# Windowed attention of a four-layer convolution kernel: blocks of 128 queries, scores of four heads issued together, one ring for scores and probabilities

## The diff under test

The list is made by blocks instead of by pairs of heads. One step `s` issues the scores of all four heads for one half of the keys, into both slots (four banks), and VectorE empties them in two steps, `e0` (heads 0 and 1) and `e1` (heads 2 and 3). Two such steps, s(2Q) and s(2Q + 1), make a block. Within a block the list of an engine is now: scores of the first half; `sum` of block q - 2; exp of head 4q - 4; e0; turn of head 4q - 5; norm of q - 3; exp of 4q - 3; e1; turn of 4q - 4; the first of the steps x, k or v, q; the first half of the values of q - 2 (`pva`); proj in even blocks; scores of the second half; exp of 4q - 2; e0; turn of 4q - 3; exp of 4q - 1; e1; the second of x, k or v, q; the second half of the values (`pvb`) with the turned reciprocals; turn of 4q - 2; res in even blocks. The two heads 4q - 5 and 4q - 4 are turned one directly behind the other.

`Tb` and `Pb` (4 buffers each) become one ring `TP` of 8: the exponential overwrites its scores. The exponential no longer waits for transposes; the evacuation of the first half waits for the transposes eight heads back. The slots, the `PTp` banks, the buffers `PT` and the loads and stores are as before.

```diff
-    for s in range(512 + 8):
...
+    for q in range(256 + 4):
+        blk, wi, wj, t = q // 64, q // 8 % 8, q // 2 % 4, q % 2
...
+                more = make(18 * blk + 2 * wi + wj + 2)[2 * t:2 * t + 2]
...
+        at("s", 2 * q, 512)
+        at("sum", q - 2, 256)
+        at("exp", 4 * q - 4, 1024)
+        at("e0", 2 * q, 512)
+        at("turn", 4 * q - 5, 1024)
+        at("norm", q - 3, 256)
+        at("exp", 4 * q - 3, 1024)
+        at("e1", 2 * q, 512)
+        at("turn", 4 * q - 4, 1024)
+        order += more[:1]
+        at("pva", q - 2, 256)
+        if q >= 4 and q % 2 == 0:
+            at("proj", q // 2 - 2, 128)
+        at("s", 2 * q + 1, 512)
+        at("exp", 4 * q - 2, 1024)
+        at("e0", 2 * q + 1, 512)
+        at("turn", 4 * q - 3, 1024)
+        at("exp", 4 * q - 1, 1024)
+        at("e1", 2 * q + 1, 512)
+        order += more[1:]
+        at("pvb", q - 2, 256)
+        at("turn", 4 * q - 2, 1024)
+        if q >= 4 and q % 2 == 0:
+            at("res", q // 2 - 2, 128)
...
-        Tb, Pb, PT = ph.bufs(4, "T", 1024), ph.bufs(4, "P", 1024), ph.bufs(8, "PT", 8, 128)
-        mx, nm = ph.buf("mx", 4, 4), ph.buf("nm", 4, 2)
+        TP, PT = ph.bufs(8, "T", 1024), ph.bufs(8, "PT", 8, 128)
+        mx, nm = ph.buf("mx", 4, 2, 4), ph.buf("nm", 4, 4)
...
+                    elif kind in ("e0", "e1") and x % 2:
+                        Q, h = x // 2, 2 * int(kind[1])
+                        pl.wait_ge(sl_dve, ended(kind, x))
+                        if Q >= 4:
+                            pl.wait_ge(e_done, 4 * Q - 14 + h)
...
-                        p = take(kind, x)
+                        p = [take("e0", x), take("e1", x)]
                         kp = Kp[(g0 + 2 * o) // 2 % (NO // 2)]
-                        for i in range(2):
-                            h = 2 * (x % 2) + i
+                        for h in range(4):
                             hp = slice(32 * h, 32 * h + 32)
...
+                            t = nc.tensor.matmul(p[h // 2][:, h % 2, :].rearrange("p (a b) -> p a b", a=2),
+                                                 Qb[qo % NO][hp, wj, :], kp[hp, :, wj * 128:wj * 128 + 256],
+                                                 start=True, stop=True)
+                            if h % 2:
+                                t.then_inc(sl_mm, 1)
...
+                        values(x, range(4))
+                    elif kind == "pvb":
+                        values(x, range(4, 8)).then_inc(pv_mm, 1)
                         pe.wait_ge(rb_done, x + 1)
...
-                        act.wait_ge(pt_mm, 2 * (x - 3))
                         act.wait_ge(rb_done, Q - 3)
-                        nc.scalar.activation(Pb[x % 4], Tb[x % 4], ACT.Exp, bias=nm[:, p % 4, x % 2:x % 2 + 1], scale=-1.0,
+                        nc.scalar.activation(TP[x % 8], TP[x % 8], ACT.Exp, bias=nm[:, Q % 4, x % 4:x % 4 + 1], scale=-1.0,
...
-                        v.wait_ge(e_done, 2 * x - 2)
-                        v.wait_ge(nm_done, x - 3)
+                        v.wait_ge(nm_done, 2 * Q - 6)
                         for i in range(2):
-                            h = 2 * (x % 2) + i
+                            h = 2 * int(kind[1]) + i
+                            if o == 0:
+                                v.wait_ge(pt_mm, 2 * (4 * Q + h - 7))
                             t = nc.vector.tensor_tensor_reduce(
```

More of the change, by code:

```diff
@@ L165, in l0_order @@
     order += [k for o in range(4) for k in make(o)]
-    for s in range(512 + 8):
-        if s < 512:
-            blk, wi, wj, i = s // 128, s // 16 % 8, s // 4 % 4, s % 4
-            if wi < 7 and s % 16 == 4:
+    for q in range(256 + 4):
+        blk, wi, wj, t = q // 64, q // 8 % 8, q // 2 % 4, q % 2
+        more = []
+        if q < 256:
+            if wi < 7 and q % 8 == 2:
                 order += [("load", 18 * blk + 2 * wi + 4 + o) for o in (0, 1)]
-            if wi == 6 and s % 16 == 15 and blk < 3:
+            if wi == 6 and q % 8 == 7 and blk < 3:
@@ L172, in l0_order @@
                 order += [("load", 18 * blk + 18 + o) for o in range(4)]
[L173 to L185, removed]
@@ L202, in l0_order, with at @@
[L202 to L207, removed]
+                more = make(18 * blk + 18 + wj)[2 * t:2 * t + 2]
+        def at(kind, x, n, per=1):
+            if 0 <= x < n * per:
+                order.append((kind, x))
+        at("s", 2 * q, 512)
+        at("sum", q - 2, 256)
+        at("exp", 4 * q - 4, 1024)
+        at("e0", 2 * q, 512)
@@ L215, in layer0 @@
     for kind, x in order:
-        if kind in ("k", "v", "q", "s0", "s1"):
-            sl_no[kind, x] = len(sl_end)
+        for key in [("e0", x), ("e1", x)] if kind == "s" else [(kind, x)] if kind in ("k", "v", "q") else []:
+            sl_no[key] = len(sl_end)
             by = "a" if kind in "kq" else "v"
@@ L318, in take, with values @@
                     return slot[no % 2]
+                def values(x, part):
+                    g0, wj = octs(x), x // 2 % 4
+                    for g in part:
+                        v = Vb[(g0 + g // 2) % NO]
+                        for h in range(4):
+                            t = nc.tensor.matmul(Ob[x % 2][32 * h:32 * h + 32, 0:128], v[:, wj + g % 2, 32 * h:32 * h + 32],
+                                                 PT[(4 * x + h) % 8][:, g, :], start=(g == 0), stop=(g == 7))
+                    return t
                 pe.wait_ge(w_ld, 80)
@@ L345, in _ @@
                         t.then_inc(sl_mm, 1)
-                    elif kind in ("s0", "s1"):
-                        Q, o = x // 2, int(kind[1])
+                    elif kind == "s":
+                        Q, o = x // 2, x % 2
                         g0, wj, t_ = octs(Q), Q // 2 % 4, Q % 2
@@ L365, in _ @@
                                 c = (4 * g4 + g) * 128
-                                t = nc.tensor.transpose(PTp[g4][:, g * 128:(g + 1) * 128], Pb[x % 4][:, c:c + 128], d["ident"])
+                                t = nc.tensor.transpose(PTp[g4][:, g * 128:(g + 1) * 128], TP[x % 8][:, c:c + 128], d["ident"])
                             t.then_inc(pt_mm, 1)
-                    elif kind == "pv":
-                        g0, wj = octs(x), x // 2 % 4
-                        pe.wait_ge(sl_dve, max(ended("v", g0 + i) for i in range(4)))
+                    elif kind == "pva":
+                        pe.wait_ge(sl_dve, max(ended("v", octs(x) + i) for i in range(4)))
                         pe.wait_ge(b_ok, 1)
@@ L402, in _ @@
                         if x >= NO:
[L403 removed]
+                            act.wait_ge(sl_mm, sl_no["e1", 16 * last_row(x - NO) + 15] + 1)
                         if kind == "k":
```

40 lines of the change are left out of this document (10 added, 30 removed).

## The program it belongs to

```python
xp = jnp.pad(x, ((0, 0), (8, 8), (8, 8), (0, 0)), mode='reflect')
# w: 2 x 8 x 8 windows of 32 x 32 pixels, one every 16 pixels; center: the inner 16 x 16 of each
q = (center @ Wq.T + bq)   # 256 queries a window, 4 heads of 32
k, v = kv @ Wk.T + bk, kv @ Wv.T + bv   # 1024 keys and values a window
attn = jnp.einsum('bhqd,bhkd->bhqk', q, k) * 32 ** -0.5
attn = softmax(attn + bias[:, start:start + 256, :][None])   # relative positions
out = jnp.einsum('bhqk,bhkd->bhqd', attn, v)
return out.transpose(0, 2, 1, 3).reshape(-1, 256, 128) @ Wp.T + bp
```

## The kernel as it stood

| | us |
|---|---|
| median of 3 runs | 17439.1 |
| lowest and highest run | 17406.28, 17441.4 |
| span of the profiled execution | 17434.3 |
| attention stage in it | 76 to 3097 |

### One profiled run, no edit

The page is one execution under the profiler, slowest core; times in us unless marked ns, Lnnn a source line. Parts: engine busy times, 40 slices in busy tenths (PEclk is TensorE's granted clock), DMA queues, the critical chain, the costliest instruction groups (busy, mean ns, idle before and its releaser), DMA issues. The chain is left out here.

```text
span 17434.3 us, 303249 instructions
## 1 busy us (share of the span) xinstructions
PE 14999.7 (86%) x109786; PEld 10888.3 (62%) x109786; DVE 15172.8 (87%) x19332; ACT 14292.4 (82%) x28231; POOL 11441.1 (66%) x7881
## 2 busy tenths in 40 slices
PE   8999999997349788888888888888888888888888
PEld 5666666673113566666676676666666666666664
DVE  6777777347989899999999999999999999999995
ACT  5666666334545899999999999999999999999998
POOL 1111111000110799999999999999999999999998
PEclk9999999888679999999999999999999999999999
DMA  1000000112224333333333433333333333334336
GB/s 64 12 16 16 12 16 12 62 38 64 68 59 160 138 122 122 116 120 120 124 133 134 134 131 127 133 125 122 122 118 120 120 126 131 134 134 133 128 125 243
DMA packets 810527, 1801.57 MB, mean 103 GB/s; under 512 B 201328, under 2 KB 432208, under 8 KB 803280
## 3 DMA queue, kind: packets, MB, share of 16 engines
q1 hardware_dynamic: 809040, 1782.17, 30.4%
HBM read 1505.11 MB, written 276.82 MB: 102 GB/s over the span
## 5 line engine op out<-in xcount | busy, mean ns | idle before, releaser
L1832 DVE TENSOR_TENSOR_SCAN sc_h<-ps,sc_dBu 128x512 f32<-128x512 f32 x8192 | 9441.6, 1203 | 419.1 <-ACT ps L1699 396.4
L1803 POOL TENSOR_TENSOR sc_dBu<-sc_du,sc_Bb 128x2048 f32<-128x2048 f32 x2048 | 9310.9, 4546 | 9.0 <-DMA sc_Bb<-BD 7.6
L1699 ACT ACTIVATE ps<-sc_de,sc_A 128x512 f32<-128x512 f32 x8192 | 5920.5, 772 | 205.9 <-DVE sc_h L1832 195.6
L1666 PE MATMUL ps<-base,sc_h 128*128 128x128 f32 x32768 | 4637.4, 281 | 1493.9 <-DVE sc_h L1832 645.9
L1764 ACT ACTIVATE sc_hs<-ps,sc_CT 128x256 f32<-128x256 f32 x12288 | 5176.7, 553 | 154.9 <-PE ps L1666 115.3
L1666 PEld LDWEIGHTS ps<-base,sc_h 128*128 128x128 f32 x32768 | 3585.2, 142 | 2576.6 <-DVE sc_h L1832 2242.3
L1678 PE MATMUL ps<-base,sc_hs 128*128 128x128 f32 x32768 | 4344.7, 276 | 0.9 <-ACT sc_Yd L1771 0.4
L1678 PEld LDWEIGHTS ps<-base,sc_hs 128*128 128x128 f32 x32768 | 3704.4, 142 | 602.9 <-issue 496.2
L449 DVE CUSTOM_DVE_ANT_0 l_T<-ps,l_rel 128x512 f32<-128x512 f32 x2048 | 1329.0, 686 | 840.8 <-PE ps L357 840.8
L302 POOL TENSOR_SCALAR l_nm<-l_mx 128x1 f32<-128x1 f32 x1024 | 270.7, 279 | 2531.7 <-DVE l_mx L449 2531.7
L416 ACT ACTIVATE l_P<-l_T,l_nm 128x1024 f32<-128x1024 f32 x1024 | 1176.8, 1149 | 319.4 <-POOL l_nm L302 319.4
(11 more groups left out here) (252 smaller groups left out, 14651.6 us busy)
## 6 DMA issues: line engine op xcount, KB each, us to landing
sc_Bb<-BD SPq DMA_DIRECT2D x2048, 512.0 KB, 6.2
sc_u<-U SPq DMA_DIRECT2D x256, 512.0 KB, 4.6
Y<-sc_Yt SPq DMA_DIRECT2D x256, 512.0 KB, 3.3
U<-cv_u SPq DMA_DIRECT2D x32, 2048.0 KB, 13.1
sc_Yt<-Y SPq DMA_DIRECT2D x128, 512.0 KB, 8.6
gt_y<-Y SPq DMA_DIRECT2D x128, 512.0 KB, 8.6
l_raw<-in_x SPq DMA_DIRECT2D x72, 288.0 KB, 4.3
st_x<-in_x SPq DMA_DIRECT2D x8, 2048.0 KB, 15.6
```

What stands on the lines that cost most here:

```text
L1666: t = nc.tensor.transpose(hT[g][:, j, h * 128:(h + 1) * 128], h_[:, h, k * 128:(k + 1) * 128], d["ident"])
L1699: nc.scalar.activation(dA[q % 3], de[n % 2][:, h, s0 * SL:(s0 + 1) * SL], ACT.Exp, scale=par[pno(n) % 2][3][:, h, m:m + 1]).then_inc(ex_do ...
L1803: nc.gpsimd.tensor_tensor(dBu[x % 3], du[n % 2][:, :, s0 * SL:(s0 + 1) * SL].unsqueeze(1).broadcast_to([128, 2, 2, SL]), Bb[x % NBB].unsqu ...
L1832: nc.vector.tensor_tensor_scan(hr[P % 3][:, x % 2, h, ::step], dA[(2 * x + h) % 3][:, ::step], dBu[P % 3][:, x % 2, h, ::step], 0.0, ALU.m ...
```

## Forecast, written ahead of the run

TensorE was taken to bound the attention stage. A timetable of the new block with its waits gave 84.9 us per eight-block row and 2733 us for 3011, a gain of 278: 17161 us, range 17030 to 17390.

## On the chip

The kernel now needs 1.4% less time.

| | us |
|---|---|
| before, median of 4 runs beside it | 17440.25 (17406.28 to 17445.51) |
| after, median of 4 runs | 17185.76 (17180.37 to 17190.35) |
| ratio, with its 95% interval | 0.9859 (0.9847 to 0.987) |
| forecast, range | 17161, 17030 to 17390 |

The kernel became 254 us faster, 1.4%; the forecast said 278. The time lies 25 us above the forecast.

What follows compares the result with a forecast made beforehand.

Steps and rivals of the forecast that it cites:

- e0: VectorE's emptying of heads 0 and 1's scores: 1.18 to 2.41 us in the first half, holding its bank copy.
- The quad: TensorE's scores of four heads: four row groups run at once, 1.07 us, where two pairs in turn would take 2.12.
- rival 1: TensorE's scores: four heads run as two pairs, +412 us, 17573 us, slower than before; chance 0.06.
- Rival 2: TensorE's scores: row groups share something, four heads cost between one and two pairs, 17315 to 17430 us; chance 0.10.
- The turned pair: Two heads transposed back to back in the first half: TensorE waits 0.45 us for ScalarE and 0.3 for VectorE.
- The residual (b): VectorE's two residual rows (0.5 us) still run when the next evacuation could start: 0.1 us in an even block.
- k, q and v (a): Projections on TensorE: k and q each wait 0.45 us for a slot (1.6 and 1.4 in all); v none, 1.13.
- rival 4: Attention stage: the waits are hidden and TensorE's 9.4 us a block decide, 16850 us, half of it 17000; chance 0.08.
- The statistics (c): VectorE's row statistics (1.29 us, once in 8 blocks) delay the evacuation and the first half: 1.2 us.
- The ring (d): Exponentials overwriting the scores on ScalarE, same instruction and size: nothing gained; VectorE's new wait is hidden by a copy.
- The exponential (e): ScalarE's exponential for the second of the heads turned together, needed at 2.40 us, ends about 1.3, 1.1 to spare.
- Rival 3: TensorE's granted clock falls behind the new waits: one fall a block costs 392 us, 17553 us; chance 0.08.

Runs made afterwards that it cites:

- the last version: Kernel after with k and q behind the values, v between the turned heads, norm earlier, and two heads' second-bank copies on ScalarE: 17005.63 us, ratio 0.9759.

## Review

### Why the prediction was right, and where it was off

**The quad.** 1.07 us was forecast and measured, and the kernel with two pairs in turn lost what rival 1 had said, within 5 us. That it came so near is partly luck: plain blocks lost 1.98 us where rival 1 had 1.6, blocks with k, with v and q or with the statistics only 1.2 to 1.5. That kernel also shows that the forecast rested on this one number: with 2.25 for 1.07 the change is slower than before.

**Rival 2** falls by the same row: four matmuls of 1.05 us in 1.07 are a factor of 3.9. The Trainium skill's 3.07 (TensorE: Matmul & The Clock Gate, "Measured speedup vs the span model"), from which a quad of 1.37 had been estimated, is not what these four show. Why that figure is lower was not tried.

**The turned pair.** Waits of 0.45 and 0.3 were forecast; 0.33 for ScalarE and, in a plain block, 0.25 for VectorE stand in the waits. In points of time, counted from the quad at 1547.22, the second head starts at 2.49 for 2.40, the weights of its second half load at 3.14 for 3.15, and it is through at 3.73 for 3.74: ScalarE lets it go 0.1 later than worked out, and that comes off the wait for VectorE, whose copy sets the end. The odd first half is 4.73 for 4.75. The experiment that moved the copy to ScalarE took the second wait away, as it should if e0 on VectorE was its cause.

**The second half** was forecast at 4.36 and is 4.45. The mis-sized term is the step from VectorE's last accumulator row to the next quad: 0.05 taken, 0.15 measured (1556.89 to 1557.04). It stands once in each half that VectorE ends. That VectorE's chain is what ends it is shown by the last version: one copy less in the chain, and the half became 4.24. The projection has 0.63 to the quad for 0.53 (1551.96 to 1552.59), and no wait for another engine stands there. The residual (b), put at 0.1, is hidden in plain blocks: so an even block is 9.82 for 9.74 and an odd one 9.18 for 9.11. Behind a k it isn't: there it holds e0 back and costs the next half, the one with v, 0.12, as the run with k and q behind the values showed.

**k, q and v (a).** The waits of k and q were 0.47 and 0.37 for 0.45 each; a block with k lasts 11.38 for 11.34. With v and q it is 11.83 for 11.64: v "finds its slot empty" was right, but v takes 1.21 to the values, as in the earlier trace rows, for the 1.13 taken, and the quad behind waits for VectorE to empty v from its slot (18.0 us over 61 times above), a wait that the timetable had left out: the half values ahead of it take 1.13 to the quad for 1.01.

**The sum.** 4 x 0.07 + 2 x 0.04 + 2 x 0.19 and 0.02 for the statistics are 0.76 us a row: 85.65 for 84.9. Over 32 rows that is 24 us, and the gain missed its forecast by 24. In the old block the share of k, v and q is 0.91 by the counts and lengths given for it, not 0.86; of the prices only rival 4's rests on that.

**The statistics (c)** were 1.2 in the forecast, 1.22 in the blocks that have them, and 1.21 a row when left out. **The ring (d)** was nothing, as forecast, by a run of its own in the old order. **The exponential (e)** did not hold the turned pair: the second head waited for ScalarE's and VectorE's copies. (Where the waits put 26 idle stretches of 0.76 us of the weight loads down to the exponential, they are the time in which the quad of a second half runs; TensorE itself has no wait there.)

**Rival 3**, the clock, happened only in small. The stretches of 3.4 us at 0.50 in the stage of the kernel after number three, each behind the statistics' wait (the rows show the first: busy times ahead of the fall, then in it); before there were 11 of the kind:

```profile
709.30:712.70 3.40, 1.62 (x14) 1.18 (x12) 3.40 (x10) 3.03 (x7) 0.29 (x1) 1.00 0.76 169
712.70:716.10 3.40, 3.40 (x26) 3.14 (x28) 2.24 (x6) 0.49 (x2) 0.00 (x0) 0.50 0.73 166
```

Some 780 waits of 0.2 to 0.5 us in the table of waits above did nothing to it. Not every wait at the statistics did either: before, a fall stood behind 11 of 30 such waits (27 of them 1.18 or 1.19 us, three 1.04), after only behind the three that lasted 1.45, not behind the 28 of 1.23. In the kernel before, a row lasts 94.66 us with a fall and 93.05 without, so eight falls fewer are some 13 us of the gain. The forecast held them without naming them: its old block of 11.76 us has the falls in it, its new row has none. The Trainium skill's case of a clock that swings in a kernel cycling through banks (the same page, "A second HAM failure mode: psum-queue depth-cycling") is not what these rows show: no fall follows the short waits, and the three stand behind the statistics' wait. How near it was is seen in the version with the values in one piece, where the clock fell 19 times instead of three; even that is far from the 180 falls that rival 3 needed. **Rival 4** did not happen in the change itself; the last version shows that 180 us of it were to be had by other moves.

### What to carry to other kernels

When pieces of the bounding engine are merged, its busy time falls at once, but what the pieces had covered comes out as waits: here 437 us less work became 258 us. Draw one block as a timetable of all engines, with each bank's next user and the measured step from one engine to the next (0.15 us from VectorE to TensorE here), and then move work that meets a wait to a place where its bank is free, as with k and q; v, moved into a wait, met another and gained nothing. When a copy is handed to a less busy engine, look at the small instruction behind it in that engine's queue and at who waits for it.

### What the runs showed that was not expected

**The clock at the start.** Before, the granted clock stayed at 0.50 from 82 to 114 us with TensorE busy all of that time on pairs and transposes. In the kernel after it rose at about 95 us, with TensorE busy for only 8.99 of the 12.5 us ahead, on quads and transposes:

```profile
82.00:94.50 12.50, 8.99 (x38) 4.06 (x35) 6.80 (x20) 4.18 (x8) 1.07 (x4) 0.50 0.01 1
...
95.00:110.00 15.00, 13.37 (x147) 8.68 (x145) 12.67 (x35) 11.38 (x23) 2.49 (x10) 1.00 0.00 1
```

It isn't the quad: in the kernel with pairs in turn the clock rose at 99 us, again before the first values. Nor is it the ring: with the ring alone the clock stayed at 0.50 to 114 us, as before. In the other kernels of the new order it rose at 88 to 95 us. What in that order makes it was not tried.

**Neighbours on TensorE.** The same q costs 0.87 us ahead of transposes and 1.06 ahead of values, k 1.08 and 1.25. By the single records, half of the difference lies at either end. From the last of q's four records to the next piece it is 0.22 us ahead of transposes and 0.31 ahead of values; from the first to the second it is 0.22 where q follows without a wait, and 0.32 in the kernel after, where it starts behind one. So the neighbour is worth about 0.1 us a change here, and the start behind a wait as much again.
